# Global attention on one core: SyncE issues the stores of k before the loads of q

**Trace summary.** How to read it: one execution, slowest core, us unless ns; L and a number is a source line. 1 busy time by engine, 2 the same in 40 slices (tenths; PEclk the granted TensorE clock), 3 DMA queues, 4 the chain that set the end, 5 groups by cost and what they waited for, 6 DMA issues and landing times. The chain is left out here.

```text
span 8358.6 us, 158437 instructions
## 1 busy us (share of the span) xinstructions
PE 7153.1 (86%) x43712; PEld 4231.8 (51%) x43712; DVE 5562.3 (67%) x13785; ACT 4172.3 (50%) x9832; POOL 3175.4 (38%) x3564
## 2 busy tenths in 40 slices
PE   7897777777688989998999975888887999899997
PEld 4554444444355556665566641222224666556664
DVE  4555677777455568885677755666666888577775
ACT  2222555555322246663566623555555666356662
POOL 0001243444300046662566703111115666256660
PEclk9998777777799999999999997898998999999999
DMA  1000121212000000000000002122110000000001
GB/s 35 0 0 10 45 51 35 51 35 51 15 1 1 1 23 1 1 1 17 5 1 0 1 20 52 40 51 51 48 38 23 1 1 1 18 4 1 1 1 40
DMA packets 130692, 160.47 MB, mean 19 GB/s; under 512 B 75743, under 2 KB 120490, under 8 KB 124714
## 3 DMA queue, kind: packets, MB, share of 16 engines
q1 hardware_dynamic: 128042, 151.15, 7.3%
q10 hardware_dynamic: 1920, 1.57, 0.1%
HBM read 96.60 MB, written 37.75 MB: 16 GB/s over the span
## 5 line engine op out<-in xcount | busy, mean ns | idle before, releaser
L999 ACT ACTIVATE loc_probs_s<-loc_s,loc_biases,loc_rn 128x192 f32<-128x192 f32 x2048 | 1031.6, 511 | 549.7 <-DVE loc_biases L896 449.7
L795 POOL TENSOR_TENSOR loc_probs_s<-loc_probs_s,loc_rs 128x384 f32<-128x384 f32 x1024 | 887.8, 867 | 521.4 <-DVE loc_rs L901 521.4
L1550 DVE TENSOR_REDUCE rotary_tops<-rotary_a 128x1 f32<-128x512 f32 x1024 | 651.6, 685 | 355.1 <-PE rotary_a L1840 353.4
L1111 PE MATMUL loc_s<-loc_kT,loc_qT 64*128 64x192 f32 (+1 forms) x4096 | 884.8, 336 | 0.0
L776 POOL TENSOR_TENSOR loc_rn<-loc_ss,common_minus_half 128x16 f32<-128x16 f32 x256 | 748.2, 2923 | 165.2 <-DVE loc_ss L856 131.3
L1111 PEld LDWEIGHTS loc_s<-loc_kT,loc_qT 64*128 64x128 f32 x4096 | 609.2, 186 | 383.1 <-issue 383.1
L1550 DVE TENSOR_REDUCE causal_tops<-causal_a 128x1 f32<-128x128 f32 (+3 forms) x1024 | 469.0, 487 | 353.9 <-PE causal_a L1843 350.7
L1704 ACT ACTIVATE rotary_pT<-rotary_b 128x512 f32<-128x512 f32 x1024 | 541.6, 605 | 313.5 <-PE rotary_b L1870 311.2
L889 DVE TENSOR_REDUCE loc_tops<-loc_s 128x2 f32<-128x384 f32 x1024 | 564.8, 552 | 173.8 <-PE loc_s L1111 125.6
L319 ACT ACTIVATE moe_sg<-moe_g 128x512 f32<-128x512 f32 x448 | 265.1, 597 | 779.6 <-PE moe_u L365 779.3
L259 DVE TENSOR_TENSOR moe_h<-moe_sg,moe_u 128x512 f32<-128x512 f32 x448 | 304.7, 686 | 470.5 <-ACT moe_sg L319 443.0
(11 more groups left out here) (262 smaller groups left out, 16767.4 us busy)
## 6 DMA issues: line engine op xcount, KB each, us to landing
causal_q_rows<-causal_q_held SPq DMA_DIRECT2D x48, 384.0 KB
causal_k_rows<-causal_k_held SPq DMA_DIRECT2D x48, 384.0 KB
rotary_q_rows<-rotary_q_held SPq DMA_DIRECT2D x48, 384.0 KB
rotary_k_rows<-rotary_k_held SPq DMA_DIRECT2D x48, 384.0 KB
causal_k_held<-causal_parts SPq DMA_DIRECT2D x80, 128.0 KB, 3.1
rotary_k_held<-rotary_parts SPq DMA_DIRECT2D x80, 128.0 KB, 5.1
ffn_shifted<-stage_Y SPq DMA_DIRECT2D x64, 128.0 KB
ffn_shifted<-stage_Y SPq DMA_DIRECT2D x64, 127.0 KB
```

Source lines behind the costliest of these rows:

```text
L795: pl.tensor_tensor(p_, p_, rs[:, k, :].unsqueeze(2).broadcast_to([P, 2, BAND]), ALU.mult)\
L999: act.activation(probs[:, k % 8, j, H:2 * P], s_bank[k % 2][:, j * BAND:(j + 1) * BAND], ACT.Exp, bias=bias[:, k, j:j + 1], scale=rn[:, k ...
L1111: ins = pe.matmul(bank[:, j * BAND + skip:(j + 1) * BAND], qT[rows, t % 2, h // 2, :], kT[rows, h // 2, t * P - WINDOW + skip:(t + 1) * P] ...
L1550: v.tensor_reduce(tops[:, par, b, h:h + 1], a_bank[a % 3][:, 0:keys], AX.X, ALU.max, negate=True).then_inc(self.top.sem, 1)
```

**Starting point.**

| What | Value |
|---|---|
| Median of 3 runs | 8386.83 us (8361.09 to 8394.87) |
| The profiled execution's own time, its span | 8360.34 us, 8358.6 us |
| PE, DVE, ACT, POOL busy, share of the span | 86%, 67%, 50%, 38% |
| Window 880 to 2300 us, causal attention: PE busy, granted clock | 1081.73 us, 0.78 |
| Window 5066 to 6280 us, rotary attention: PE busy, granted clock | 976.21 us, 0.89 |
| Store of a part of q, issue to landing, median | 1.7 us in both stages |
| Store of a part of k, issue to landing, median | 3.1 us causal, 5.1 us rotary |

**Task.**

```python
# causal attention; rotary is the same without the mask, with a rotation of q and k
q, k, v = split(layernorm(x) @ w_qkv)            # 16 heads of 8 channels, 512 tokens
attn = einsum('bhqd,bhkd->bhqk', q, k) * scale    # causal: -inf above the diagonal
out = einsum('bhqk,bhkd->bhqd', softmax(attn), v)
x = x + out @ w_proj
```

**Modification.** SyncE's list becomes: q's stores, k's stores (each still as soon as its part is ready), the wait for q's stores, q's loads, the wait for k's stores, k's loads. Addresses, sizes, buffers and all waits of other engines stay the same.

```diff
-                def spread(g, par, x):
+                def store(g, x):
 
                     name, stores = (("q", Q_STORES), ("k", K_STORES))[x]
-                    stored, spread_x = ((self.stored_q, self.spread_q), (self.stored_k, self.spread_k))[x]
-
+                    stored = (self.stored_q, self.stored_k)[x]
                     for n0, i in enumerate(stores):
                         if n0 < SPLIT:
                             sp.wait_ge(self.part.sem, self.part.at(g, 3 * x + i + 1))
                         sp.dma_start(held[name][n0 * HD:(n0 + 1) * HD, :, :], parts[:, x, i, :])\
                             .then_inc(stored.sem, 16)
+
+                def load(g, par, x):
+
+                    name, stores = (("q", Q_STORES), ("k", K_STORES))[x]
+                    stored, spread_x = ((self.stored_q, self.spread_q), (self.stored_k, self.spread_k))[x]
                     sp.wait_ge(stored.sem, stored.at(g, len(stores)))
                     rows = SPLIT * HD
                     for a in range(SPLIT):
...
                 def body(g, par, there):
                     for s in range(SLOTS):
-                        for x in range(2):
-                            for d, _ in in_slot(s, PARTS[x] + 2):
-                                if d in there:
-                                    spread(g + d, later(d, par), x)
+                        for d, _ in in_slot(s, PARTS[0] + 2):
+                            if d in there:
+                                store(g + d, 0)
+                        for d, _ in in_slot(s, PARTS[1] + 2):
+                            if d in there:
+                                store(g + d, 1)
+                                load(g + d, later(d, par), 0)
+                                load(g + d, later(d, par), 1)
```

**Outcome.** The kernel now needs 1.3% more time.

The changed kernel takes 8497.15 us (median of 4 runs, 8492.57 to 8508.11) against 8390.85 us before (median of 4, 8361.09 to 8399.16). The ratio is 1.0134, with an interval of 1.011 to 1.0158: slower by 106 us by the medians, and by about 110 us by the ratio.

The account below looks back on a forecast made before the run. It took the landing of k's loads, ahead of the next sequence's first score matmul, to set the pace; 15 x (6.0 causal + 3.2 rotary) = 138 us, taken as 133, gave 8520 us, between 8440 and 8590.

Parts of the forecast that it names:

- the landing of k's loads sets the pace: Both global attention stages: TensorE waits 15 times in each, 4.3 us causal and 6.2 us rotary; any delay is paid in full.
- The causal term: Causal attention stage: both sets land at 1581.0 instead of 1573.3, 7.7 us later, less 1.7 of start-up, so 6.0 a sequence.
- 1.7 for the start: Both attention stages: some 1.7 us of start-up of k's loads now hides behind q's loads, taken off each sequence's loss.
- The rotary term: Rotary attention stage: loads end at 5619.9 instead of 5615.0, 4.9 us later, less 1.7, so 3.2 a sequence.
- The sum: Both attention stages: 15 x (6.0 + 3.2) = 138 us slower, taken as 133.
- The 5 us taken off for queues that fill better: Both attention stages: 138 us lowered to 133, as both sets together may fill the queues a little better.
- The way to the other side: Both attention stages: six loads fill the engines at 204 GB/s, sets take 11.6 us; about 8417 us; within 0.5%: chance 0.09.

**Why the prediction was right.**

**The main cause.** The change moved q's three loads of 384 KB from a time in which ScalarE was still making k's parts to the end of k's stores, just ahead of k's loads, and TensorE needs both sets before its next score matmul. Its waits for them grew from 64.2 to 143.7 us in the causal attention and from 92.3 to 130.1 us in the rotary one, 117 us together, and the kernel from 8391 to 8497 us, ratio 1.0134 (1.011 to 1.0158). That it is q's bytes was shown by cutting q's loads to a sixteenth: then the changed kernel took 8359.57 us and the kernel before 8343.59, 16 us apart instead of 106. That it is their lateness was shown by issuing just k's first store ahead of q's loads, which delays q's loads by half a microsecond or less and left the time where it was (8387.21 us, ratio 1.0011, 0.9993 to 1.0029), and by issuing two ahead, which delays them by 3.8 and 2.2 us and gave a bit over half of the loss (1.0079).

**That the landing of k's loads sets the pace.** Right in the main. The prediction read from 15 waits in each stage that any delay there is paid in full. Longer waits of 117 us cost 106 to 110 us. That the two are so close is partly chance: in the causal stage 22 us of the delay came back in another wait (see the sum below), and in the rotary stage the profile also has TensorE busy for 41 us more at a lower granted clock, which is not shown to be the change's.

**The causal term, 6.0 us a sequence.** Right in kind, a little large: 5.3 us. The prediction took 9.3 us for one set of loads and 18.6 for two, less 1.7 for the start. Measured from issue to matmul, one set took 10.6 us and two took 18.0 in the causal stage, 10.3 and 17.3 in the rotary one. So the second set adds 7.4 and 7.0 us, where the prediction had 18.6 - 1.7 - 9.3 = 7.6. Against that stands what the new order hides, the wait for k's stores to land: q's loads go out 0.1 us after k's last store, where k's loads went out 2.2 us after it. The net is 7.4 - 2.1 = 5.3. The prediction read this landing from one sequence, as 1.55 us, and that is the larger part of its error here.

**The rotary term, 3.2 us a sequence.** Also right in kind: 2.6 us. The prediction said that k's stores had stood behind q's loads there and that this comes back. It did: the stores' landing fell from 5.1 to 1.8 us, and the loads no longer wait for them: q's go out 0.1 us after k's last store, where k's went out 4.5 us after it. These 4.4 us are less than the 7.0 us that the second set adds, and 2.6 us are left. The Trainium skill, "DMA: Bandwidth & Descriptors", section "Queues, rings and completion order", says that each engine takes a queue's descriptors in the order of the ring; the landing times agree. That k's stores behind q's loads cost time on the path before was seen with q's loads cut to a sixteenth in the old order: the rotary waits fell from 92.3 to 46.6 us.

**The sum.** 15 x (6.0 + 3.2) = 138, taken as 133; the waits say 15 x (5.3 + 2.5) = 117, and the kernels are 106 us apart by their medians. The terms were too large by 0.7 us a sequence in the causal stage, most of it the landing that is hidden now, and by 0.6 us in the rotary one, all of it the second set of loads. The 5 us taken off for queues that fill better did not come from that, as the share of the engines stayed where it was. Part of the longer causal waits was absorbed as well, which the prediction did not have: TensorE's waits for the parts of the maxima, which GpSimd makes, fell from 60.1 to 38.3 us. The row before, from the view of PE's waits:

```profile
PE causal_m L1849 <- POOL causal_topp L1416: 60.1, 28, 5.4
```

And after:

```profile
PE causal_m L1857 <- POOL causal_topp L1424: 38.3, 16, 5.0
```

The likely reason is that GpSimd goes on with its work while TensorE stands, so that the next wait is shorter; no run tests this alone. The other kernels bear it out: with q's loads early in the causal stage this wait was 60.9 us (rotary stage alone changed) and 56.9 us (one store of k ahead), with two stores ahead 45.6 us, and with the causal stage alone changed 41.9 us. The causal stage had 79.5 us more of waits for k's rows, 22 us less of these, and took 54 us more in the profile.

**The way to the other side, that six loads in a row would fill the engines.** It didn't happen. While both sets ran the engines' share was 0.74 and they moved 159 GB/s, not 1 and the 204 GB/s that this way needed. Six loads in a row ran at the same share as three do.

**What stays open.** The split between the stages, and the part of the granted clock. Changed alone, the rotary stage cost 66 us and the causal one 97 (64 and 83 by the medians), which is more than the whole change together. Another estimate comes from the profiles, by the stretch from the first to the last score matmul of a stage. The causal stage took 1335, 1328 and 1322 us in three kernels with q's loads early or half a microsecond late, and 1389 and 1400 us in the two where this stage has the change: 66 us more on average. The rotary stage took 1198, 1222 and 1258 us in three such kernels and 1270 and 1275 us in the two where this stage has it: 47 us more on average, with a scatter as large as that. TensorE was busy for 984, 1012 and 1055 us of these rotary stretches with q's loads early or nearly so, and for 1032 and 1025 us with the change. The ranges overlap, so no run shows that longer waits also lower the granted clock, and none rules it out for a few tens of microseconds. What sets that clock from one execution to the next was not tried.

**What to carry to other kernels.**

Before a transfer is moved behind another one, ask what it was hidden behind. Here k's first store could go ahead at no measured cost, since it hardly delayed q's loads. Those loads had been running in a gap that the next producer left, and put at the end of that gap they stood in front of the loads that TensorE waits for. When a store is slow to land because loads stand ahead of it in its queue, compare the wait for the stores that you would gain (4.4 us a sequence in the rotary stage, 2.1 in the causal one) with the time of those loads if they have to run in the open (7.0 and 7.4 us).

**What the runs showed of the hardware.**

- Two sets of three 384 KB loads, back to back, took 18.0 and 17.3 us from issue to use, one alone 10.6 and 10.3. The second adds 7.4 and 7.0 us, 30% less than the first costs. The first also pays for its start and its end: in the rotary sequence the packets of the loads end about 1 us before the matmul, and the DMA share is 0.04 in the last 2.1 us. While the loads run the share is 0.74 to 0.75, with one set queued or with two.
- A store of 128 KB landed 1.8 us after its issue in the rotary stage with nothing in front of it, and 5.1 us after it behind three loads of 384 KB on the same queue (medians).
- The same rotary code with the same waits took different times in different executions. With the old order of the rotary stage its window was 1197.5 us long in one kernel (granted clock 0.90, waits 92.3 us) and 1221.5 us in another (0.87, waits 92.4 us). With one store of k ahead it was even longer, with waits of 87.9 us; the row, a window of that kernel's rotary stage:

```profile
5088.50:6346.80 1258.30, 1055.29 (x5048) 343.66 (x5048) 777.70 (x1459) 683.18 (x1285) 212.21 (x440) 0.84 0.18 43
```

That is 61 us more than before with 71 us more of TensorE's busy time, at the same number of matmuls, while the timed runs of that kernel are on average no slower than the kernel before (ratio 1.0011). The two profiles were taken at the ends of the scatter: 8415.92 us, the slowest of ten executions with one store ahead, and 8360.34 us, among the fastest of the kernel before. A difference of some 50 us between single profiles of this stage is no evidence for a change.
